# A decoder layer on one core: taking in a finished down-projection ahead of the gate product of the same step

## The chip, the core and the metric

The kernel runs on one core of a Trainium2 chip. The metric is the time of one execution in microseconds, as the device measures it. Three runs of the kernel before gave 1673.59, 1676.1 and 1677.09 us, so the median is 1676.1 us.

## The reference

The input x is 8 batches of 512 tokens by 512 channels, with a context of which the first 512 rows of 128 channels are used. Three blocks follow each other, each added to its own input:

```
x = x + dilated_attention(layernorm(x))
x = x + cross_attention(layernorm(x), ctx, Wq, Wkv_expand, Wout)
x = x + ffn(layernorm(x), w_gate, w_up, w_down)
...
gate = q_act(x) @ q_w(w_gate).T
up   = q_act(x) @ q_w(w_up).T
inter = silu(gate) * up
out  = q_act(inter) @ q_w(w_down).T
```

Here q_act and q_w round to a small float format with one power of two as scale for each block of 32 elements. The dilated attention has 16 heads of 32 channels in segments of 128 tokens, where each head sees every second token. The cross attention has 16 heads and is causal. The feed-forward block has 2048 inner channels.

## The kernel before, in words

The weights are quantised once at the start. Then the 8 batches go one after the other. For each batch there is a cross-attention stage of 16 units, and after it a feed-forward stage of 21 steps (P1_STEPS). The self-attention of the next batch is interleaved with the feed-forward steps of this one, so that the last batch has a feed-forward stage with nothing beside it. A batch has 4 tiles of 128 tokens (T), and a tile has 4 chunks of 512 inner channels, so steps 0 to 15 each treat one chunk (CHUNKS).

Every engine has its own order, written out by hand as a loop over the steps; the engines meet through semaphores. In step i of the feed-forward stage:

- TensorE multiplies chunk i by the gate and up weights (gate_up, line 1179) into two banks, "A" or "B" in turn; from step 4 on it does the down product of chunk i - 4 (down, line 1201) into bank "O", four chunks adding up to one tile; then it transposes the quantised chunk i - 3 (turn_inter, line 1190), and last comes its part of the self-attention (attend_tensor, lines 637, 645, 529, 655) or, from step 16 on, the transposes of the next batch's normalised tiles (turn_xn, line 1087) and its first projections (line 529).
- ScalarE takes silu of the gate half (line 993) and copies the transposed chunk i - 3 from PSUM (iq_t, line 1001); then it has its part of the self-attention, with an exp that needs another function table (line 619), and the normalisation for the cross attention (xn, line 522).
- VectorE multiplies up and silu (gated, line 836), takes the block maxima (810), cuts them to powers of two (813), makes scales (843) and their reciprocals (844). Then GpSimd scales the chunk (scale_inter, line 694), VectorE clips the chunk of the step before to fp8 (round_inter, line 806), and GpSimd scales that back (scale_back, line 694, which the profile shows as iq<-q,scale).
- VectorE's part of the self-attention is attend_vector: moments (498 to 500), normalisation (511), sum of the exponentials (576), reciprocals (578), the product with them (585), and the shift (516). After line 585 GpSimd adds the result to x (x_in, line 544).

The change is about take_down(t), line 850, with its one instruction at line 853. When the four chunks of a tile have been multiplied by the down weights, it adds bank "O" to the residual x_res, and so frees the bank for the next tile. It is done in steps 7, 11, 15 and 19. Down product 4t + 3, the last one of tile t, is issued by TensorE in step 4t + 7 right behind gate_up(4t + 7), and the first of tile t + 1 in step 4t + 8 waits until the bank is free:

```
until_freed(pe, ("interT", i))
if m == 0:
    until_free(pe, label)
```

keep_busy is a helper that puts a few matmuls without use into the order of TensorE where it would wait otherwise.

Of the kernel before, what the change touches and what calls it, by code (L numbers as in the profile page):

```python
# [106 lines left out]
def decoder_layer(nc, x, ctx_t, wq_t, wkv_t, wo_t, w_gate, w_up, w_down, out):  # L107
# [3 lines left out]
    T = N // P  # L111
# [15 lines left out]
    with es:  # L127
# [81 lines left out]
        def where(label):  # L209
            return SLOT[slot_of[label][0]]  # L210
# [9 lines left out]
        def until_filled(eng, label):  # L220
            s, k = slot_of[label]
            eng.wait_ge(filled[s], k + 1)
# [5 lines left out]
        def free(ins, label):  # L228
            ins.then_inc(freed[slot_of[label][0]], 1)
# [437 lines left out]
        with nc.Block() as block:  # L667
# [77 lines left out]
            def _(dve):  # L745
# [11 lines left out]
                def maxima(u, pr):  # L757
                    oc, qt = units[u]
                    until_filled(dve, ("scores2", oc, qt, pr))
                    dve.tensor_reduce(nmx2[:, u % UNITS, 2 * pr:2 * pr + 2],  # L760
                                      where(("scores2", oc, qt, pr))[:, :, 0:(qt + 1) * P], AX_X, ALU.max,
                                      negate=True).then_inc(S["nmx_ready"], 1)

                def take_probs(u, pr):
                    oc, qt = units[u]
                    m = (qt + 1) * P

                    hh = 2 * pr
                    label = ("probsT2", oc, qt, hh)
                    until_filled(dve, label)  # L770
                    if u and hh == 0:
                        until_values(dve, u - 1)
                    free(dve.tensor_copy(pt2[:, hh, 0:m], where(label)[:, 0, 0:m]), label)  # L773

                def recips(u):
                    oc, qt = units[u]
                    until_freed(dve, ("scores2", oc, qt, 0))
                    until_freed(dve, ("scores2", oc, qt, 1))
                    link(dve.reciprocal(rcp2[:, u % UNITS, :], sum2[:, u % UNITS, :]))
                    if u >= 2:  # L780
                        until_filled(dve, ("recipT", *units[u - 2]))
                    dve.tensor_copy(recip_x[:, u % 2, :].rearrange("p (h d) -> p h d", h=4),
                                    rcp2[:, u % UNITS, :].unsqueeze(2).to_broadcast([P, 4, HD])).then_inc(S["rx_ready"], 1)

                def take_out(oc):
                    until_filled(dve, ("outT", oc))
                    until_freed(dve, ("recipT", oc, LAST_QT))
                    free(dve.tensor_tensor(out_n[:, oc % OC, :], where(("outT", oc))[:, 0, :],  # L788
                                           recip_t[:], ALU.mult), ("outT", oc))

                def take_y(t):
                    label = ("y", t)
                    until_filled(dve, label)
                    if t >= T and t % T == 0:
                        dve.wait_ge(S["stored"], 2 * 16 * t)
                    free(dve.tensor_tensor(x_res[:, t % T, :], where(label)[:, 0, :], x_in[:, t % T, :], ALU.add), label)

                def moments3(t):
                    until_freed(dve, ("y", t))
                    moments_of(dve, link, x_res[:, t % T, :], 3, t)  # L800
# [14 lines left out]
                def quantise_x(t):  # L815
                    r = RING + t % 2
                    dve.wait_ge(S["rstd3_ready"], t + 1)
                    if t:
                        dve.wait_ge(S["q8x_ready"], t)
                    link(normalise(dve, x_f[:], x_res[:, t % T, :], 3, t))  # L820
                    powers_of(x_f[:], RING)
                    if t >= 2:

                        dve.wait_ge(S["xq_ready"], t - 1)
                    link(dve.tensor_scalar(scale6[:, r, :], top[:, RING, :], TINY, ACT_SHIFT, ALU.max, ALU.mult))
                    dve.reciprocal(rscale[:, RING, :], scale6[:, r, :]).then_inc(S["scale_x"], 1)

                def round_x(t):
                    dve.wait_ge(S["x_scaled"], t + 1)
                    clip(q8[:, RING + t % 2, :], x_f[:]).then_inc(S["q8x_ready"], 1)  # L830

                def gated(i):
                    label = ("gateup", i)
                    r = i % RING
                    dve.wait_ge(S["silu_ready"], i + 1)
                    free(dve.tensor_tensor(inter[:, r, :], where(label)[:, 1, :], silu[:, i % 2, :],  # L836
                                           ALU.mult), label)
                    until_freed(dve, label)
                    powers_of(inter[:, r, :], r)
                    if i >= RING:  # L840

                        dve.wait_ge(S["iq_ready"], i - RING + 1)
                    link(dve.tensor_scalar(scale6[:, r, :], top[:, r, :], TINY, ACT_SHIFT, ALU.max, ALU.mult))
                    dve.reciprocal(rscale[:, r, :], scale6[:, r, :]).then_inc(S["scales_ready"], 1)  # L844

                def round_inter(i):
                    dve.wait_ge(S["scaled_ready"], i + 1)
                    clip(q8[:, i % RING, :], inter[:, i % RING, :]).then_inc(S["q8_ready"], 1)

                def take_down(t):  # L850
                    label = ("down", t)
                    until_filled(dve, label)
                    free(dve.tensor_tensor(x_res[:, t % T, :], where(label)[:, 0, :], x_res[:, t % T, :],
                                           ALU.add), label)

                def head(b, i):
                    if i == 17:
                        low_xt2(b * T)
                        low_xt2(b * T + 1)
                    if i == 18:  # L860
                        low_xt2(b * T + 2)
                    if i == 19:
                        low_xt2(b * T + 3)
# [4 lines left out]
                for b in range(B):  # L868

                    first, end = b * UNITS, (b + 1) * UNITS  # L870
                    for pr in range(2):
                        maxima(first, pr)
                    for u in range(first, end):
                        oc, qt = units[u]
                        more = oc % OC + 1 < OC
                        if u + 1 < end:
                            maxima(u + 1, 0)
                        take_probs(u, 0)
                        recips(u)
                        if place[qt] == 0 and oc % OC:  # L880
                            take_out(oc - 1)
                        if u + 1 < end:
                            maxima(u + 1, 1)
                        take_probs(u, 1)
                    take_out((b + 1) * OC - 1)

                    last = b + 1 == B
                    take_y(b * T)
                    moments3(b * T)
                    take_y(b * T + 1)  # L890
                    quantise_x(b * T)
                    take_y(b * T + 2)
                    moments3(b * T + 1)
                    round_x(b * T)
                    if not last:
                        attend_vector(dve, link, b + 1, 0)
                    take_y(b * T + 3)
                    if not last:
                        attend_vector(dve, link, b + 1, 1)
                    for i in range(P1_STEPS):  # L900
                        if i < CHUNKS:
                            gated(b * CHUNKS + i)
                        if i % 4 == 3 and i > 4:
                            take_down(b * T + i // 4 - 1)
                        if 1 <= i <= CHUNKS:
                            round_inter(b * CHUNKS + i - 1)
                        if i in STATS_AT:
                            moments3(b * T + STATS_AT[i])
                        if i >= 2 and not last:
                            attend_vector(dve, link, b + 1, i)  # L910
                            head(b + 1, i)
                        if i % 4 == 0 and i // 4 + 1 < T:
                            quantise_x(b * T + i // 4 + 1)
                        if i % 4 == 1 and i // 4 + 1 < T:
                            round_x(b * T + i // 4 + 1)
# [380 lines left out]
```

## Time and profile before

| what | value |
|---|---|
| median of three runs | 1676.1 us |
| the profiled execution's own time | 1672.65 us |
| its span, from the first to the last instruction | 1670.9 us |
| TensorE (PE), matmuls | 1385.5 us busy, 83% |
| VectorE (DVE) | 1147.6 us busy, 69% |
| ScalarE (ACT) | 854.8 us busy, 51% |
| GpSimd (POOL) | 547.2 us busy, 33% |
| mean granted clock of TensorE | 0.971 of full speed |
| feed-forward stage of the first batch, 283 to 371 us | PE 72.22, DVE 73.13, ACT 42.58, POOL 54.11 us busy of 88.00 |
| line 836 (gate product) | 128 times, mean 677 ns |
| line 853 (taking in of a down-projection) | 32 times, median 628 ns |

The busy shares are means over stages with different bounds, so they don't say what one instruction's place is worth. For that the timeline of a stage has to be followed. PE is the matmul itself, PEld the loading of its stationary operand. A bracket behind a row of the timeline gives the idle time of the engine just before it, and who ended it.

### The profile page before, as it was taken

Reading aid. Unit: us, or ns where it says so; the run is one execution under the profiler, and the core shown is the slowest. Engines: PE = TensorE matmul, PEld = TensorE weight load, DVE = VectorE, ACT = ScalarE, POOL = GpSimd, SP = SyncE. Lnnn points to the kernel's source line nnn. Section 1 sums busy time; section 2 is a strip of 40 time slices with the busy share of each in tenths; the row PEclk is TensorE's granted clock in tenths of the full one; section 3 lists DMA queues with packets and bytes.
Section 4 is the critical chain, followed back from the end, with each engine's and each line's share of the span. In section 5 each row is a group of like instructions: output and inputs, shape, how many; then the busy total and the mean of one; then the engine's idle time right before and its main releaser. Section 6 shows DMA issues by size and latency. Waiting matters only on the chain.

```text
span 1670.9 us, 31184 instructions
## 1 busy us (share of the span) xinstructions
PE 1385.5 (83%) x11267; PEld 802.3 (48%) x11344; DVE 1147.6 (69%) x2475; ACT 854.8 (51%) x2098; POOL 547.2 (33%) x494
## 2 busy tenths in 40 slices
PE   1224899879988899889988899889988899889987
PEld 0113564445544555445544565445544564445533
DVE  8994456975578556975578556965588556965576
ACT  2542464456634564456635564456635564456622
POOL 6882001650046101650046101650046101650055
PEclk9999999999999999989999999989999999989999
DMA  5311000000010000000000001000010000000001
GB/s 196 112 57 39 1 2 26 7 14 14 2 27 14 20 1 27 7 18 10 2 26 14 20 1 26 7 20 7 2 26 14 20 2 26 7 20 2 2 0 26
DMA packets 25285, 36.07 MB, mean 22 GB/s; under 512 B 2480, under 2 KB 10672, under 8 KB 25136
## 3 DMA queue, kind: packets, MB, share of 16 engines
q1 hardware_dynamic: 25136, 34.09, 7.6%
q8 instruction: 93, 1.52, 0.4%
q14 instruction: 56, 0.46, 0.1%
HBM read 25.69 MB, written 8.39 MB: 20 GB/s over the span
## 4 chain that ended last, share of the span: by engine, by line
PE 41%; DVE 31%; ACT 11%; issue 6%; POOL 2%; DMA 0%; SPq 0%; ACTq 0%; POOLq 0%; DVEq 0%
PE psum L1101 9%; PE psum L1118 8%; PE psum L529 7%; DVE top L810 6%; PE psum L1139 4%; DVE inter L836 4%; PE psum L1155 4%; DVE q L806 3%; PE psum L1104 3%; ACT p L955 3%; DVE nmx L760 2%; ACT silu L993 2%; DVE top L813 2%; DVE x_f L511 2%; DVE tmp L585 2%
## 5 line engine op out<-in xcount | busy, mean ns | idle before, releaser
L760 DVE TENSOR_REDUCE nmx<-psum 128x2 f32<-128x1024 f32 (+3 forms) x256 | 210.7, 823 | 167.3 <-PE psum L1104 166.6
L506 POOL TENSOR_TENSOR rstd<-var_eps,minus_half 128x1 f32<-128x1 f32 x96 | 58.2, 610 | 795.3 <-DVE var_eps L500 795.1
L955 ACT ACTIVATE p<-psum,nmx 128x384 f32<-128x384 f32 (+3 forms) x512 | 266.2, 527 | 63.8 <-DVE nmx L760 42.8
L1118 PE MATMUL psum<-ident,p 128*128 128x128 f32 x1280 | 204.8, 281 | 12.7 <-ACT pt L979 6.9
L773 DVE COPY pt<-psum 128x512 f32<-128x512 f32 (+3 forms) x256 | 124.7, 487 | 129.1 <-PE psum L1118 127.5
L1101 PE MATMUL psum<-k_f,q_f 32*128 32x512 f32 (+3 forms) x1024 | 206.8, 480 | 5.8 <-ACT p L955 5.3
L1201 PE MATMUL psum<-wd_sb,iq_t 128*128 128x512 bf16 x483 | 147.9, 425 | 74.3 <-ACT iq_t L1001 44.6
L694 POOL TENSOR_TENSOR inter<-inter,rscale 128x512 f32<-128x512 f32 x128 | 140.1, 1094 | 184.9 <-DVE rscale L844 183.1
L1118 PEld LDWEIGHTS psum<-ident,p 128*128 128x128 f32 x1280 | 138.7, 140 | 53.6 <-issue 19.0
L979 ACT COPY pt<-psum 128x512 f32<-128x512 f32 (+3 forms) x256 | 109.3, 427 | 97.7 <-PE psum L1118 95.5
L694 POOL TENSOR_TENSOR iq<-q,scale 128x512 bf16<-128x512 fp8e4 x128 | 143.7, 1123 | 8.7 <-DVE q L806 8.7
L1179 PE MATMUL psum<-wg_sb,xq_t 128*128 128x512 bf16 x504 | 130.0, 380 | 19.2 <-DVE inter L836 19.2
L836 DVE TENSOR_TENSOR inter<-psum,silu 128x512 f32<-128x512 f32 x128 | 86.6, 677 | 68.2 <-ACT silu L993 66.6
L993 ACT ACTIVATE silu<-psum 128x512 f32<-128x512 f32 x128 | 76.0, 594 | 109.4 <-PE psum L1179 109.1
L1179 PE MATMUL psum<-wu_sb,xq_t 128*128 128x512 bf16 x510 | 131.1, 379 | 0.1
L1155 PE MATMUL psum<-wo_sb,xn 128*128 128x512 f32 x256 | 114.7, 596 | 6.5 <-DVE xn L788 6.5
L1201 PEld LDWEIGHTS psum<-wd_sb,iq_t 128*128 128x128 bf16 x512 | 49.7, 104 | 141.4 <-ACT iq_t L1001 57.2
L1001 ACT COPY iq_t<-psum 128x512 bf16<-128x512 bf16 x128 | 74.7, 583 | 83.1 <-PE psum L1190 83.1
L428 PE MATMUL psum<-ident_b,w_q 128*128 128x128 bf16 x192 | 26.3, 309 | 108.8 <-POOL w_q L335 104.8
L1101 PEld LDWEIGHTS psum<-k_f,q_f 32*128 32x128 f32 x1024 | 76.8, 183 | 61.7 <-issue 43.1
L955 ACT ACTIVATION_READ_ACCUMULATOR p<-psum,nmx 128x1 f32 x512 | 102.9, 201 | 0.0
L529 PE MATMUL psum<-x_t,wq_hl 128*128 128x512 f32 (+1 forms) x480 | 99.9, 357 | 0.5 <-ACT k_f L943 0.2
(104 smaller groups left out, 2436.0 us busy)
## 6 DMA issues: line engine op xcount, KB each, us to landing
x_in<-in_x_dram SPq DMA_DIRECT2D x32, 256.0 KB, 4.0
out_dram<-x_res SPq DMA_DIRECT2D x64, 128.0 KB, 2.4
w_raw<-in_w_gate_dram SPq DMA_DIRECT2D x16, 256.0 KB, 2.7
w_raw<-in_w_up_dram SPq DMA_DIRECT2D x16, 256.0 KB, 3.0
w_raw<-in_w_down_dram SPq DMA_DIRECT2D x16, 256.0 KB, 3.6
ctx_in<-in_ctx_t_dram SPq DMA_DIRECT2D x8, 256.0 KB, 2.9
wq_raw<-in_wq_t_dram SPq DMA_DIRECT2D x1, 1024.0 KB, 8.3
wo_sb<-in_wo_t_dram SPq DMA_DIRECT2D x1, 1024.0 KB, 10.0
```

Of the source, the lines that this page charges most:

```text
L529: last = pe.matmul(dst, w, x, start=(n == 0), stop=(stop and n == len(terms) - 1))
L694: pool.tensor_tensor(dst.rearrange("p (n k) -> p n k", k=BLOCK), src.rearrange("p (n k) -> p n k", k=BLOCK), scales.unsqueeze(2).to_broadc ...
L760: dve.tensor_reduce(nmx2[:, u % UNITS, 2 * pr:2 * pr + 2], where(("scores2", oc, qt, pr))[:, :, 0:(qt + 1) * P], AX_X, ALU.max, negate=Tru ...
L773: free(dve.tensor_copy(pt2[:, hh, 0:m], where(label)[:, 0, 0:m]), label)
L836: free(dve.tensor_tensor(inter[:, r, :], where(label)[:, 1, :], silu[:, i % 2, :], ALU.mult), label)
L955: ins = act.activation(p2[:, (4 * u + hh) % P2_RING, 0:m], where(label)[:, hh % 2, 0:m], ACT.Exp, bias=nmx2[:, u % UNITS, hh:hh + 1], accu ...
L993: act.activation(silu[:, i % 2, :], where(label)[:, 0, :], ACT.Silu).then_inc(S["silu_ready"], 1)
L1101: pe.matmul(where(label)[:, j, 0:m], q_f[rows, oc % 2, qt * P:(qt + 1) * P], k_f[rows, oc % 2, 0:m], start=True, stop=False)
L1118: last = pe.transpose(where(label)[:, 0, kt * P:(kt + 1) * P], p2[:, (4 * u + hh) % P2_RING, kt * P:(kt + 1) * P], ident[:])
L1155: last = pe.matmul(where(label)[:, 0, :], out_n[:, oc, t % T * P:(t % T + 1) * P], wo_sb[:, oc, :], start=(oc == 0), stop=(oc == OC - 1))
L1179: last = pe.matmul(where(label)[:, j, :], xq_t[:, t % 2, c * P:(c + 1) * P], w[:, c, m * CH:(m + 1) * CH], start=(c == 0), stop=(c == C - 1))
L1201: last = pe.matmul(where(label)[:, 0, :], iq_t[:, i % RING, j * P:(j + 1) * P], wd_sb[:, 4 * m + j, :], start=(m == 0 and j == 0), stop=(m ...
```

## The change

In VectorE's order of a feed-forward step, take_down moves from behind gated to before it. In step 19 there is no gated, so nothing changes there. The orders of TensorE, ScalarE, GpSimd and SyncE stay as they are, and no instruction is added or taken out.

```
                     for i in range(P1_STEPS):
+                        if i % 4 == 3 and i > 4:
+                            take_down(b * T + i // 4 - 1)
                         if i < CHUNKS:
                             gated(b * CHUNKS + i)
-                        if i % 4 == 3 and i > 4:
-                            take_down(b * T + i // 4 - 1)
                         if 1 <= i <= CHUNKS:
                             round_inter(b * CHUNKS + i - 1)
```

VectorE's order in step 7 of a batch's feed-forward stage (step 11 has the same rows), before; inter is the chunk, q its fp8 form, xn the normalised tile of the self-attention:

```order
L836 TENSOR_TENSOR inter<-psum,silu 128x512
L810 TENSOR_REDUCE top<-inter 128x16
L813 TENSOR_SCALAR top<-top 128x16
L843 TENSOR_SCALAR scale<-top 128x16
L844 RECIPROCAL rscale<-scale 128x16
L853 TENSOR_TENSOR x_res<-psum,x_res 128x512
L806 TENSOR_SCALAR q<-inter 128x512
L511 TENSOR_SCALAR xn<-x_in,moments,rstd 128x512
L576 TENSOR_REDUCE sum<-e 128x8
```

and now:

```order
L853 TENSOR_TENSOR x_res<-psum,x_res 128x512
L836 TENSOR_TENSOR inter<-psum,silu 128x512
L810 TENSOR_REDUCE top<-inter 128x16
L813 TENSOR_SCALAR top<-top 128x16
L843 TENSOR_SCALAR scale<-top 128x16
L844 RECIPROCAL rscale<-scale 128x16
L806 TENSOR_SCALAR q<-inter 128x512
L511 TENSOR_SCALAR xn<-x_in,moments,rstd 128x512
L576 TENSOR_REDUCE sum<-e 128x8
```

Line 853 has moved over five rows, and the clip (806) now stands right behind the reciprocal (844).

VectorE's order in step 15, now; before, line 853 stood between lines 844 and 806 here too:

```order
L806 TENSOR_SCALAR q<-inter 128x512
L853 TENSOR_TENSOR x_res<-psum,x_res 128x512
L836 TENSOR_TENSOR inter<-psum,silu 128x512
L810 TENSOR_REDUCE top<-inter 128x16
L813 TENSOR_SCALAR top<-top 128x16
L843 TENSOR_SCALAR scale<-top 128x16
L844 RECIPROCAL rscale<-scale 128x16
L806 TENSOR_SCALAR q<-inter 128x512
L576 TENSOR_REDUCE sum<-e 128x8
L578 RECIPROCAL rcp<-sum 128x8
L585 TENSOR_TENSOR tmp<-psum,rcp 64x8x32 x2
```

The first row belongs to step 14. Behind the clip comes the sum directly, as there is no normalisation (511) in step 15.

## Rows read from the trace of the kernel before

**Rows 1.** The chain that ended last, shares of the span by engine.

```profile
PE 41%; DVE 31%; ACT 11%; issue 6%; POOL 2%; DMA 0%; SPq 0%; ACTq 0%; POOLq 0%; DVEq 0%
```

**Rows 2.** Waits by pair: us in total, times, longest us.

```profile
PE psum L1201 <- DVE x_res L853: 28.5, 10, 3.4
DVE x_res L853 <- PE psum L1201: 17.3, 8, 7.1
```

**Rows 3.** Timeline, fourth batch, step 7: start us, us, engine, line.

```profile
880.73 1.52 PE L1201 MATMUL psum<-wd_sb,iq_t 128*128 128x512 bf16 x4 [2.52 <-ACT iq_t L1001]
...
884.48 0.15 DVE L500 TENSOR_SCALAR var_eps<-moments 128x1 f32<-128x1 f32 x1
884.77 0.69 DVE L836 TENSOR_TENSOR inter<-psum,silu 128x512 f32<-128x512 f32 x1
...
886.80 0.63 DVE L853 TENSOR_TENSOR x_res<-psum,x_res 128x512 f32<-128x512 f32 x1
886.96 1.05 POOL L694 TENSOR_TENSOR inter<-inter,rscale 128x512 f32<-128x512 f32 x1 [1.41 <-DVE rscale L844]
887.35 0.95 DVE L806 TENSOR_SCALAR q<-inter 128x512 fp8e4<-128x512 f32 x1
888.22 0.54 DVE L511 TENSOR_SCALAR xn<-x_in,moments,rstd 128x512 f32<-128x512 f32 x1
888.67 0.68 DVE L576 TENSOR_REDUCE sum<-e 128x8 f32<-128x512 f32 x1
```

**Rows 4.** Timeline, first batch, step 3, which has no taking-in.

```profile
303.83 0.36 DVE L806 TENSOR_SCALAR q<-inter 128x512 fp8e4<-128x512 f32 x1
304.00 1.10 POOL L694 TENSOR_TENSOR inter<-inter,rscale 128x512 f32<-128x512 f32 x1 [1.19 <-DVE rscale L844]
304.11 1.26 DVE L511 TENSOR_SCALAR xn<-x_in,moments,rstd 128x512 f32<-128x512 f32 x1
305.30 0.67 DVE L576 TENSOR_REDUCE sum<-e 128x8 f32<-128x512 f32 x1
```

**Rows 5.** Timeline, step 11 of the first and of the fourth batch.

```profile
338.99 1.04 PE L1201 MATMUL psum<-wd_sb,iq_t 128*128 128x512 bf16 x4 [2.53 <-ACT iq_t L1001]
...
901.54 1.85 PE L1201 MATMUL psum<-wd_sb,iq_t 128*128 128x512 bf16 x4 [2.52 <-ACT iq_t L1001]
...
905.58 0.69 DVE L836 TENSOR_TENSOR inter<-psum,silu 128x512 f32<-128x512 f32 x1 [1.14 <-ACT silu L993]
```

**Rows 6.** Timeline, fourth batch, steps 15 and 16.

```profile
919.80 1.04 PE L1201 MATMUL psum<-wd_sb,iq_t 128*128 128x512 bf16 x4 [0.76 <-ACT iq_t L1001]
...
923.71 0.58 ACT L1001 COPY iq_t<-psum 128x512 bf16<-128x512 bf16 x1
923.85 0.69 DVE L836 TENSOR_TENSOR inter<-psum,silu 128x512 f32<-128x512 f32 x1 [2.15 <-ACT silu L993]
...
926.42 0.95 DVE L806 TENSOR_SCALAR q<-inter 128x512 fp8e4<-128x512 f32 x1
...
927.03 1.49 PE L1201 MATMUL psum<-wd_sb,iq_t 128*128 128x512 bf16 x3 [3.43 <-DVE x_res L853]
...
928.24 0.86 DVE L585 TENSOR_TENSOR tmp<-psum,rcp 64x256 f32<-64x256 f32 x2
```

**Rows 7.** Timeline, fourth batch, steps 17 to 19.

```profile
932.47 0.16 DVE L516 SCALAR_TENSOR_TENSOR shift<-moments,rstd 128x1 f32<-128x1 f32 x1 [0.66 <-POOL rstd L506]
...
933.39 0.82 ACT L522 ACTIVATE xn<-x_in,shift,rstd 128x512 f32<-128x512 f32 x1
...
936.48 3.49 PE L529 MATMUL psum<-x_t,wq_hl 128*128 128x256 f32 x24
```

**Rows 8.** One stretch: its bounds, length, PE busy (count), granted clock, DMA.

```profile
925.50:932.30 6.80, 5.07 (x19) 0.50 0.19 42
```

**Rows 9.** Timeline, last batch, step 15.

```profile
1655.08 1.03 PE L1201 MATMUL psum<-wd_sb,iq_t 128*128 128x512 bf16 x4
...
1655.91 0.69 DVE L836 TENSOR_TENSOR inter<-psum,silu 128x512 f32<-128x512 f32 x1 [0.41 <-ACT silu L993]
```

More of the change, by code:

```diff
@@ L900, in _ @@
                     for i in range(P1_STEPS):
+                        if i % 4 == 3 and i > 4:
+                            take_down(b * T + i // 4 - 1)
                         if i < CHUNKS:
                             gated(b * CHUNKS + i)
-                        if i % 4 == 3 and i > 4:
-                            take_down(b * T + i // 4 - 1)
                         if 1 <= i <= CHUNKS:
```

## The prediction

> **What bounds the kernel now.** I read the chain of waits first, then the waits by pair, then the timeline of one batch (the fourth) step by step, and last the granted clock. The chain runs through TensorE for 41% of the span and through VectorE for 31% [rows 1], so neither engine alone sets the time: they hand it to each other, and a stretch has to be looked up for its own bound. The waits by pair name the two places where the moved instruction matters: TensorE waits 28.5 us in 10 places for the taking-in of a down-projection (line 853), and VectorE waits 17.3 us in 8 places for a finished one [rows 2]. Seven of the ten waits are one and the same, 3.43 us long, once in each of the first seven batches [rows 6]: step 16's down product needs the one bank that take_down(2) frees, and take_down(2) stands behind the gate product of step 15. The other three, 28.5 - 7 x 3.43 = 4.5 us, lie in the last batch. The eight waits of VectorE are those of step 19, which the change doesn't touch, since there is no gate product there.
>
> From step 7 to step 11 VectorE has next to no idle time; from step 11 on it waits for ScalarE's silu, 1.14 us in step 11 [rows 5] and 2.15 us in step 15 [rows 6]. These waits are the cover that the moved instruction can use.
>
> **The change, step 7 (7 batches).** One instruction of 0.63 us goes from behind the five instructions of the gate product to before them. Its input is ready: the down product started at 880.73 and took 1.52 us, to 882.25 [rows 3]. VectorE is free from 884.63 (884.48 + 0.15) and the gate product starts at 884.77, so the take-in hides 0.14 us. A take-in holds up the next instruction by 0.55 us (886.80 to 887.35), so the gate product starts at 884.63 + 0.55 = 885.18. From its start to the instruction behind its reciprocal it is 2.03 us (884.77 to 886.80): the clip of step 6 starts at 887.21.
>
> Here the neighbours change their cost. The clip (line 806) takes 0.95 us behind the take-in, since GpSimd's scaling started at 886.96 and ran for 1.05 us; it ends 0.3 us after that [rows 3]. In step 3, with no take-in between reciprocal and clip, the clip takes 0.36 us, GpSimd starts behind it, and then the normalisation (line 511) is the one that waits: 1.26 us instead of 0.54 [rows 4]. From the clip's start to the sum (line 576) that is 1.47 us. So the sum starts at 887.21 + 1.47 = 888.68, against 888.67 now: step 7 costs **0.0 us**. The take-in was a filler under GpSimd's transfer, and moving it exposes the normalisation. By the Trainium skill (SBUF — State Buffer, "Who interferes with whom") a VectorE instruction with one input in SBUF doesn't contend with GpSimd, while a tensor_scalar may take the shared ports and then one of the two blocks fully. The rows agree (0.95 against 0.36 for one and the same clip). Had the clip's 0.95 been its own cost, step 7 would gain 0.14 and step 11 0.55 us.
>
> **Step 11.** The down product is done at 901.54 + 1.85 = 903.39, and VectorE stands idle for 1.14 us before the gate product at 905.58 [rows 5]: the whole take-in hides there. The gate product stays, and the sum comes at 905.58 + 2.03 + 1.47 = 909.08 instead of 905.58 + 3.90 (884.77 to 888.67, the same instructions) = 909.48. **0.40 us** gained. VectorE is busy without a wait up to the shift of step 13, on which ScalarE's queue (normalisation, silu, two table loads, silu) hangs, so this carries to the gate product of step 15.
>
> **Step 15.** The down product is done at 920.84, and 2.15 us of idle time cover the take-in [rows 6]. The gate product starts at 923.85 - 0.40 = 923.45, its clip at 925.48. There is no normalisation here, so the clip is free of its wait at no price: next start after 0.28 us (303.83 to 304.11, rows 4) instead of 0.87 (887.35 to 888.22, rows 3). The product with the reciprocals (line 585) is now 1.82 us behind the clip (926.42 to 928.24) and comes at 925.48 + 1.82 - 0.59 = 926.71, against 928.24: **1.53 us** earlier. TensorE's down product of step 16 no longer waits for the bank but for ScalarE's copy (923.71 + 0.58 - 0.40 = 923.89) and starts near 923.95 instead of 927.03. Of these 3.1 us only 1.53 count at first, since the transposes for the next batch wait for line 585.
>
> **The tail up to the next batch's first projection.** Stats, rstd and shift follow line 585 through GpSimd, and give the shift at 932.47 - 1.53 = 930.94 [rows 7]. What else moves is the clock: it is at half (1.2 of 2.4 GHz) from 925.5 to 932.3, with 5.07 us of matmuls in it [rows 8], behind the long idle time. Three values: (a) the same half-clock stretch now lies over more work, at most 6.5 us of it: (6.5 - 5.07)/2 = 0.7 us given back, 0.8 gained; (b) the clock costs what it costs now: 1.53; (c) no fall: TensorE keeps ahead, and the last normalisation can follow the shift near 931.24 (0.14 us behind its end at 931.10, an estimate), against 933.39 [rows 7], 2.15 us, which then passes through ScalarE's copies to the projection at 936.48. The longest idle time left in the tail is about 2.1 us (down product and transposes of step 16 done near 925.4, line 585 done near 927.6). A wait of 2.53 us once left the clock up (1.04 us for four matmuls), another of 2.52 us did not (1.85 us) [rows 5]. So I take a value between (b) and (c), **1.8 us a batch**: 7 x 1.8 = 12.6 us.
>
> By the Trainium skill (TensorE: Matmul & The Clock Gate, "HAM oscillation — how this bites in real kernels") an array left waiting long enough falls to the slow clock and does its next burst there; by that rule alone the broken-up wait would give case (c). Rows 8 agree on the fall, and nothing here shows the split wait.
>
> **Last batch.** There is no self-attention beside it and VectorE has no idle time in steps 7 and 11; the take-in costs there what it cost, but its bank is free one gate product earlier. The bounds are 4.5 us (all three waits gone) and 1.8 (two clips freed at 0.59 each, and 0.6 of the rest). In step 15 there is a new wait: the down product is done at 1655.08 + 1.03 = 1656.11, and the gate product starts at 1655.91 now [rows 9], so the take-in holds it back by 0.2 + 0.55 = 0.75 us, and with it the last scaling of GpSimd. I take 4.5 - 0.75 - 0.5 for GpSimd's queue = **3.2 us**.
>
> **Sum.** 12.6 + 3.2 = 15.8 us. The profiled execution took 1672.65 us (span 1670.9) and would take 1656.9; the median of the three runs is 1676.1, 3.45 above it, and gives **1660.3**. A measurement of this kernel can tell about 0.2%, 3.4 us, from no change.
>
> **Rivals.**
> 1. Full clock in all seven tails, case (c) with 3.7 us in the last batch: 7 x 2.15 + 3.7 = 18.8, 1657.3. For it speaks that the idle time is broken up; against it the fall behind a wait of 2.52 us. 0.23.
> 2. The slow clock takes part of the gain back, case (a) with 1.8 in the last batch: 7 x 0.8 + 1.8 = 7.4, 1668.7. For it: batches shorten by 1.5 us and the fall comes at another point of each. 0.14.
> 3. The gain of step 15 ends in another wait, so that only step 11's 0.4 us is left (the last batch's end has no cover and may keep little): 7 x 0.4 = 2.8, 1673.3. Against it: VectorE, GpSimd and ScalarE all hang on line 585 there, and all go earlier. 0.09.
> 4. Slower: VectorE works in order, and a take-in ahead of the gate product waits for the down product with the gate product, its scales and a clip queued behind, and GpSimd's scaling and TensorE's bank behind these. The slack is 2.4 us in step 7 (882.25 to 884.63), 2.2 in step 11 (903.39 to 905.58) and 3.0 in step 15 (920.84 to 923.85). If the down products came 3 us later than in the trace, the gate products would be held 0.6, 1.4 and 0.5 us, 2.5 in all, against the gain of 1.8: 7 x 0.7 = 4.9, 1681.0. It decides from about 2.5 us of lateness; nothing ahead of a down product moves later, which speaks against. 0.05.
>
> That the change doesn't do what it says is excluded by the order of VectorE's instructions: 24 take-ins move, no other engine's order does.
>
> **How the numbers follow.** The forecast itself has 0.49. Faster by over 0.2% (below 1672.7) are the forecast and rivals 1 and 2: 0.86. Within 0.2% is rival 3: 0.09, slower is rival 4: 0.05. The range takes in rivals 1 and 2 with 1.5 us below and none above for the spread of medians: 1655.8 to 1668.7; rivals 3 and 4 are left out.
>
> **What would show it.** TensorE's wait of 3.43 us for line 853 gone in the first seven batches, and 1 to 2 us at most left of the 28.5; the clip behind the gate product of steps 7, 11 and 15 at 0.36 us and the normalisation at 1.26; VectorE's wait in step 11 down from 1.14 to about 0.5 us; line 585 of step 15 some 1.5 us earlier against line 853 of step 7; the period from batch to batch down by 1.5 to 2.2. Wrong it would be if line 853 showed waits for TensorE beyond the eight of step 19 and the one of the last batch, or if the period fell by less than 0.8 us.

## The result and the profile after

| | kernel before | changed kernel |
|---|---|---|
| median, 20 runs each | 1676.34 us | 1669.72 us |
| lowest and highest run | 1672.24, 1678.83 | 1661.9, 1676.54 |
| ratio to before, 95% interval | | 0.9964 [0.9951, 0.9977] |
| profiled execution, its span, granted clock | 1672.65, 1670.9 us, 0.971 | 1665.66, 1663.9 us, 0.978 |
| PE, DVE, ACT, POOL busy | see above | 1380.1, 1147.7, 854.6, 545.4 us |

The change gains 6.0 us by the ratio (3.9 to 8.2), where 15.8 was forecast. It is faster, as forecast, but by less than half of it, and its runs spread over 14.6 us where those of before spread over 6.6. Disturbed runs, one of e2 (3813.63 us) and one of e11 (2760.53 us) below, are left out of every median and ratio.

The chain that ended last and the waits by pair (us in total, times, longest) of the changed kernel, which answer to [rows 1, 2]:

```profile
PE 43%; DVE 27%; ACT 9%; issue 7%; POOL 5%; DMA 0%; SPq 0%; ACTq 0%; POOLq 0%; DVEq 0%
```

```profile
PE psum L1201 <- ACT iq_t L1001: 48.0, 39, 2.5
...
DVE x_res L853 <- PE psum L1201: 18.2, 9, 5.2
PE psum L1087 <- DVE tmp L585: 18.2, 8, 2.6
```

TensorE no longer waits for line 853 at all: the 28.5 us in ten places are gone. VectorE's share of the chain fell from 31 to 27%. VectorE waits in a ninth place for a down product, beside the eight of step 19. What TensorE now waits for in the tail is line 585 of step 15 (seven waits of 2.41 to 2.64 us; the eighth, of 1.02, is ahead of the first batch).

The timeline of the changed kernel's fourth batch, steps 7, 11, 15 and 16, answers to [rows 3, 5, 6]. This batch starts 0.54 us later than in the trace of before (838.82 against 838.28, at the first addition of its output projection, line 796):

```profile
885.00 0.15 DVE L500 TENSOR_SCALAR var_eps<-moments 128x1 f32<-128x1 f32 x1
885.08 0.68 DVE L853 TENSOR_TENSOR x_res<-psum,x_res 128x512 f32<-128x512 f32 x1
885.67 0.68 DVE L836 TENSOR_TENSOR inter<-psum,silu 128x512 f32<-128x512 f32 x1
...
887.70 0.36 DVE L806 TENSOR_SCALAR q<-inter 128x512 fp8e4<-128x512 f32 x1
...
887.86 1.10 POOL L694 TENSOR_TENSOR inter<-inter,rscale 128x512 f32<-128x512 f32 x1 [1.78 <-DVE rscale L844]
887.98 1.26 DVE L511 TENSOR_SCALAR xn<-x_in,moments,rstd 128x512 f32<-128x512 f32 x1
...
889.16 0.67 DVE L576 TENSOR_REDUCE sum<-e 128x8 f32<-128x512 f32 x1
...
906.06 0.69 DVE L836 TENSOR_TENSOR inter<-psum,silu 128x512 f32<-128x512 f32 x1 [0.54 <-ACT silu L993]
...
921.68 0.68 DVE L853 TENSOR_TENSOR x_res<-psum,x_res 128x512 f32<-128x512 f32 x1
...
923.91 0.69 DVE L836 TENSOR_TENSOR inter<-psum,silu 128x512 f32<-128x512 f32 x1 [1.55 <-ACT silu L993]
...
924.63 0.81 PE L1201 MATMUL psum<-wd_sb,iq_t 128*128 128x512 bf16 x3 [0.96 <-ACT iq_t L1001]
...
925.94 0.36 DVE L806 TENSOR_SCALAR q<-inter 128x512 fp8e4<-128x512 f32 x1
...
927.16 0.86 DVE L585 TENSOR_TENSOR tmp<-psum,rcp 64x256 f32<-64x256 f32 x2
...
928.08 1.16 PE L1087 MATMUL psum<-ident,xn 128*128 128x128 f32 x8 [2.41 <-DVE tmp L585]
...
929.02 1.91 PE L1201 MATMUL psum<-wd_sb,iq_t 128*128 128x512 bf16 x4
```

In step 7 the clip takes 0.36 us instead of 0.95 and the normalisation 1.26 instead of 0.54, as forecast. In step 11 VectorE's wait is 0.54 instead of 1.14. In step 16 the first transposes wait for line 585, and the down product behind them runs at half clock (1.91 us for four matmuls).

A fall is a stretch in which the granted clock of TensorE is at half (1.2 of 2.4 GHz). With all times in us counted from the batch's first addition (line 796), the starts of the gate product in steps 8, 12 and 15, of line 585 of step 15, of the next batch's query projection (line 529), and the time from one first addition to the next (the period) are:

| batches | step 8 | step 12 | step 15 | line 585 | projection | to the next | clock at half from (for) |
|---|---|---|---|---|---|---|---|
| before, 3 to 7 | 52.23 to 52.28 | 73.04 to 73.08 | 85.57 to 85.60 | 89.96 to 89.99 | 98.13 to 98.30 | 187.59 to 187.73 | 43 (3.4), 63 (3.4), 87 (6.8) |
| after, 1, 4, 6 | 52.2 | 72.6 | 85.1 | 88.4 | 96.7 to 96.8 | 186.15 to 186.24 | 42 (3.4), 63 (3.4), 90 (3.4) |
| after, 3, 5, 7 | 52.8 | 73.2 | 85.8 | 89.0 | 96.4 to 96.5 | 185.86 to 185.92 | 44 (6.8) |
| after, 2 | 52.96 | 73.37 | 85.90 | 89.38 | 98.55 | 187.98 | 44 (6.8), 89 (6.8) |

In the trace of before the clock falls at the same three places in every batch from the second on (the first has no fall in step 11 and a period of 187.33 us); in the changed kernel the falls wander. Four stretches of the changed kernel answer to [rows 8] (bounds, length, busy time and count of PE, PEld, DVE, ACT and POOL, granted clock, DMA share, GB/s): steps 7 and 8 of the third batch, the same steps of the fourth, the tail of the fourth and the tail of the third.

```profile
696.90:703.70 6.80, 6.34 (x45) 4.09 (x47) 6.52 (x17) 3.98 (x7) 4.87 (x6) 0.50 0.20 42
884.60:891.40 6.80, 6.75 (x64) 3.76 (x65) 6.48 (x16) 3.38 (x7) 4.12 (x6) 1.00 0.18 39
...
929.00:932.40 3.40, 3.40 (x15) 2.23 (x13) 1.99 (x6) 1.85 (x4) 2.16 (x3) 0.50 0.02 5
742.80:749.60 6.80, 5.98 (x40) 3.95 (x41) 3.60 (x8) 4.41 (x8) 3.13 (x4) 1.00 0.01 2
```

The timeline of the third batch, step 8 and tail:

```profile
702.68 1.53 PE L1179 MATMUL psum<-wg_sb,xq_t 128*128 128x512 bf16 x4
...
705.11 0.60 ACT L993 ACTIVATE silu<-psum 128x512 f32<-128x512 f32 x1 [3.31 <-PE psum L1179]
...
705.74 0.69 DVE L836 TENSOR_TENSOR inter<-psum,silu 128x512 f32<-128x512 f32 x1 [0.68 <-ACT silu L993]
...
742.84 1.09 PE L1087 MATMUL psum<-ident,xn 128*128 128x128 f32 x8 [2.41 <-DVE tmp L585]
743.77 1.03 PE L1201 MATMUL psum<-wd_sb,iq_t 128*128 128x512 bf16 x4
```

At half clock the gate matmuls of step 8 take 1.53 us instead of 1.03 and VectorE, which hadn't waited there, waits 0.68 us for silu: the batch is 0.65 us late from step 8 on. Its tail, behind the same wait of 2.41 us as the fourth batch's, then keeps the full clock. Against the trace of before, the seven batches took 1304.25 us instead of 1313.36 (9.1 less), the last one 76.94 instead of 77.78 (0.84 less; a last batch is counted here from its first addition to the start of its last taking-in), and what lies ahead of the first addition 278.68 instead of 275.72 (2.96 more): 7.0 us in the span. The last of these isn't the change's: the other traces of this study have 275.8 to 279.6 us there, and the kernel before itself 279.58 in its second trace (e8). It is also nearly the 3.45 us by which the profiled execution of before lay below its median.

### The profile page after: what moved, and what is told of

It is laid out like the page before. It is cut to its first block, busy times and chain, and to the rows that moved or that the text cites. A ratio compares the mean times of both kernels' runs of the same rounds, so it can differ in the third digit from the quotient of the medians.

```text
span 1663.9 us, 31184 instructions
## 1 busy us (share of the span) xinstructions
PE 1380.1 (83%) x11267; PEld 800.4 (48%) x11344; DVE 1147.7 (69%) x2475; ACT 854.6 (51%) x2098; POOL 545.4 (33%) x494
## 3 DMA queue, kind: packets, MB, share of 16 engines
q8 instruction: 93, 1.52, 0.4%
## 4 chain that ended last, share of the span: by engine, by line
PE 43%; DVE 27%; ACT 9%; issue 7%; POOL 5%; DMA 0%; SPq 0%; ACTq 0%; POOLq 0%; DVEq 0%
PE psum L1101 9%; PE psum L1118 8%; PE psum L529 8%; DVE top L810 5%; PE psum L1139 4%; PE psum L1155 4%; DVE inter L836 3%; PE psum L1104 3%; ACT p L955 3%; DVE nmx L760 2%; DVE q L806 2%; DVE stats L498 2%; DVE x_f L511 2%; PE psum L1179 2%; DVE top L813 2%
## 5 line engine op out<-in xcount | busy, mean ns | idle before, releaser
L1118 PE MATMUL psum<-ident,p 128*128 128x128 f32 x1280 | 204.9, 281 | 12.7 <-ACT pt L979 6.9
L1201 PE MATMUL psum<-wd_sb,iq_t 128*128 128x512 bf16 x483 | 138.4, 402 | 49.2 <-ACT iq_t L1001 48.0
```

Of the source, the lines that this page charges most:

```text
L1118: last = pe.transpose(where(label)[:, 0, kt * P:(kt + 1) * P], p2[:, (4 * u + hh) % P2_RING, kt * P:(kt + 1) * P], ident[:])
L1201: last = pe.matmul(where(label)[:, 0, :], iq_t[:, i % RING, j * P:(j + 1) * P], wd_sb[:, 4 * m + j, :], start=(m == 0 and j == 0), stop=(m ...
```

## The experiments

Each ratio is to the kernel before, run on the same chip beside it: e1 to e4 on one chip, e5 to e8 on a second, e9 to e11 on a third. Kernels of different chips are compared by these ratios.

| label | median us (runs) | ratio, 95% interval |
|---|---|---|
| e1_only7 | 1675.39 (12) | 0.9995 [0.9985, 1.0005] |
| e2_only11 | 1675.79 (10) | 1.0001 [0.9992, 1.001] |
| e3_only15 | 1669.69 (5) | 0.9967 [0.9954, 0.998] |
| e4_after_again | 1672.57 (11) | 0.997 [0.9956, 0.9984] |
| e5_before_busy | 1670.77 (5) | 0.9968 [0.9956, 0.998] |
| e6_after_busy | 1661.66 (5) | 0.9911 [0.9898, 0.9924] |
| e7_no_last15 | 1670.89 (12) | 0.9966 [0.9943, 0.9989] |
| e8_before_again | 1676.77 (8) | 1.0002 [0.9992, 1.0012] |
| e9_after_full | 1655.34 (4) | 0.9879 [0.9864, 0.9894] |
| e10_before_full | 1668.6 (5) | 0.9958 [0.9945, 0.997] |
| e11_after_full_lastold | 1655.97 (3) | 0.9893 [0.9878, 0.9908] |

**One step at a time.** e1, e2 and e3 take the early order in one step alone (of all eight batches), e4 is the changed kernel once more:

```
+                        early = i == 7          # 11 in e2, 15 in e3
+                        if early and i % 4 == 3 and i > 4:
+                            take_down(b * T + i // 4 - 1)
                         if i < CHUNKS:
                             gated(b * CHUNKS + i)
-                        if i % 4 == 3 and i > 4:
+                        if not early and i % 4 == 3 and i > 4:
                             take_down(b * T + i // 4 - 1)
```

> Only the take-in of step 7 goes ahead of the gate product. Theory A (the orders cost what the rows say, and the clock's phase adds its own): the gate product of step 7 starts 0.4 us later and the one of step 8 at the same time as before (52.2 us after the stage's first VectorE add) in every batch in which TensorE is at full clock there, so no change: within 3 us of the kernel before. Theory B (the moved instruction of step 7 is itself what costs the missing gain): the gate product of step 8 is 0.6 us or more later in all seven batches, the median 4 us or more slower.

Measured: no difference. In the trace, step 7's gate product starts 0.37 us later than before, and step 8's 0.03 to 0.05 earlier in five of the seven batches (in the sixth, with a fall twice as long there, and in the seventh it is 0.14 to 0.17 later). Otherwise the falls stay at the places of before, and the batches keep 187.5 to 187.8 us. The term of step 7 was right.

> Only the take-in of step 11 is moved. Theory A: it hides under VectorE's wait for silu, the gate product of step 12 comes 5.33 instead of 5.73 us behind that of step 11, and 0.4 us a batch stays: 2 to 4 us faster. Theory B says nothing other for this step. If the 0.4 us is lost before the projection of the next batch, the tail behind line 585 of step 15 will be longer by as much.

Measured: no difference, where 2 to 4 us were expected, though the step does what was forecast: from the gate product of step 11 to that of step 12 it is 5.33 us instead of 5.73 in six of the seven batches. Four of the seven batches give that back and more to a fall at another place: at step 8 in the first (0.53 us), at step 12 in the second (6.50 us from gate product to gate product, and a period of 189.79), and ahead of the stage in the third and the sixth (0.88 and 0.81).

> Only the take-in of step 15 is moved. Theory A: line 585 of step 15 is 1.1 us earlier in each of seven batches, and the tail behind it takes 7.4 us (no fall of the clock) to 9.2 us (long fall) instead of 8.2, so 1 us a batch on average and nearly nothing in the last batch: 6 to 9 us faster. Theory B: it keeps the whole gain that the full change lost, 9 to 12 us faster.

Measured: 5.5 us gained (3.4 to 7.7), a little under the 6 to 9 expected and, within the noise, as much as the whole change gains. Line 585 comes 1.15 us earlier where no fall delays it; the batches take 186.37 to 187.63 us. In its trace the last batch, for which nearly nothing was expected, takes 76.19 us instead of 77.78; why wasn't followed.

> The changed kernel once more, for other phases of the clock. Theory A: the times from a stage's first add to line 585 of step 15 fall into two kinds, 88.4 us where the granted clock is full when the gate and up product of step 8 runs and 89.0 to 89.4 where it is half; the mean over seven batches differs from the first profile's. Theory B: the same times in every batch. Median 5 to 8 us faster than before.

Measured: 5.0 us gained. The two kinds are there, line 585 at 88.36 to 88.42 us in three batches and at 88.93 and 89.00 in two, but the others have 88.60 and, with a fall at step 12, 89.68; the periods are 185.79 to 186.54 us. Its runs order themselves by the granted clock: the three fastest, 1665.54 to 1666.78 us, have 0.977 to 0.981, the other eight, 1668.33 to 1676.47, have 0.971 to 0.973. The 20 runs of the first comparison do the same: the 12 below 1671 us have 0.975 to 0.980, the 8 above 0.972 to 0.976. No single period stands for the kernel. The profiled execution is the fastest of them:

```profile
core 0: 1663.8 us, clock 0.980
```

**The clock held up.** If the falls take the gain, then with TensorE kept busy the change must show its full size. The fill is made of matmuls with a stationary tile of zeros, which add nothing to an open sum, or write to a bank ahead of its use. e5 puts them into the kernel before, e6 into the changed one:

```
+    pe.matmul(where(("down", i // 4))[:, 0, :], zero_b[:], wd_sb[:, 0, :], start=False, stop=False)
...
+                        if b + 1 < B and i in (7, 11):
+                            add_zeros(b * CHUNKS + i - INTER_LAG - 1, 10)
+                        if b + 1 < B and i == 16:
+                            keep_busy(("xT2", (b + 1) * T + 1), 13)   # e6: 3
                         if INTER_LAG < i <= CHUNKS + INTER_LAG:
                             down(b * CHUNKS + i - INTER_LAG - 1)
...
+                        if b + 1 < B and i == 16:                     # e6 alone
+                            add_zeros(b * CHUNKS + 12, 8)
```

> The kernel before, with TensorE kept at work in its long waits of the first seven batches: 10 products with a zero matrix added to the open sum of the down product in the waits of steps 7 and 11, and 13 idle products into a free bank in the wait for the take-in in step 16. The output stays the same. Theory A (the clock's falls take the gain): the tail from line 585 of step 15 to the projection takes 7.4 us instead of 8.2, the gate product of step 8 stays at 52.2: 7 x 0.8 = 5.6 us faster than before, and a spread of the runs under 5 us. Theory B (the step's order costs, the clock doesn't matter): within 2 us of before.

Measured: the fill alone gives the kernel before 5.4 us, and its runs spread over 2.2 us. From line 585 to the projection it is 7.43 us instead of 8.24.

> The changed kernel with the same products in steps 7 and 11, and 3 + 8 in the two waits of step 16. Theory A: no fall in these places, so every batch has the gate product of step 8 at 52.2, line 585 of step 15 at 88.4 and the projection at 95.8: 102.4 - 100.0 = 2.4 us a batch against the kernel before, about 1 for the last batch: 16 to 19 us faster than before (1658 to 1660), and 10 to 12 faster than the kernel before with the same products. Theory B: as the changed kernel, 5 to 8 us faster than before.

Measured: 14.9 us in all (12.7 to 17.1), where Theory A had 16 to 19; 0.9911/0.9968 = 0.9943, so with the same fill the change is worth 9.6 us, with some 3 us of noise either way (an estimate from the two intervals). This pair alone doesn't set it apart from 6.0: the two traces have 1308.91 - 1302.50 = 6.4 us between their first seven batches, and the profiled execution of e6 (1665.07 us) is the slowest of its five. The projection comes 2.35 us earlier than in the kernel before, but three batches are still late by a fall around their first addition (0.7 to 1.1 us each).

**The last batch and the spread.** e7 is the changed kernel with step 15 of the last batch as before (early = not (last and i == 15)), e8 the kernel before once more.

> The changed kernel, but in the last batch the take-in of step 15 stays behind the gate product. My account of the last batch: the take-in ahead holds the gate product by 0.7 us and its scaling and clip with it, while the bank is needed no earlier than the copy for the down product, so that what the move wins (2.4 us of TensorE's wait) it partly loses at the end. If the hold is the larger part, this is 0.5 to 1 us faster than the changed kernel, otherwise 1 to 2 us slower; either may be hidden in the spread of the changed kernel, so the trace of the last batch decides.

Measured: the same as the changed kernel; what the last batch is worth can't be told from this comparison, whose interval is 7.7 us wide. Its trace shows the hold: with step 12's gate product at 59.05 us of the last batch in both, the one of step 15 is at 67.49 here and at 68.33 in e4, 0.84 us later with the early order. The end of the batch can't be compared, since here the clock is at half for 14.8 us of it. The trace also shows the spread. Its profiled execution (1677.46 us) lies near the upper end of its runs (1662.64 to 1680.12), and its first seven batches are those of the changed kernel: together 1312.46 us, only 0.9 less than before. From the fourth batch on the clock falls in the output projection ahead of the stage, where neither the trace of before nor the first one of the changed kernel shows a fall. The cores view, and the stretch ahead of the fifth batch (bounds, length, TensorE's busy time and count, granted clock, DMA share, GB/s):

```profile
core 0: 1675.7 us, clock 0.972
```

```profile
1024.70:1028.00 3.30, 3.30 (x5) 0.50 0.00 0
```

Four batches start their stage 0.7 to 1.1 us late by this (the gate product of step 0 is at 14.79 to 15.23 us instead of 14.10) and take 187.97 to 189.21 us. The twelve runs lie in two groups, six at 1662.64 to 1667.1 us with a granted clock of 0.975 to 0.982 and six at 1674.69 to 1680.12 with 0.968 to 0.973.

> The kernel before once more, for its trace. Theory A: the falls of the clock come at the same three places of every batch (steps 7 and 11, and the tail), whatever the execution, so all batches take 187.6 to 187.8 us and line 585 of step 15 is at 90.0 in each. If they came at changing places as in the changed kernel, batches would differ by 1 us or more, and the loss would not be one of the change.

Measured: the same time (1.0002), but not the same places in every batch. The first batch has a long fall at step 8 and takes 189.44 us, the second one has a fall ahead of the stage and takes 187.84, the third has none in step 11; from the fourth on the three places of before are back, and from the third on the periods are 187.32 to 187.75. So in both traces of it the order of before draws its falls back to fixed places; what makes it do so isn't settled.

**The remaining falls filled.** e9 adds to e6 what the remaining falls of its trace ask for: zero products ahead of the last output projection of every batch, and idle matmuls in the last batch. e10 is the kernel before with the same, e11 is e9 with the last batch in the order of before (early = not last).

```
+                    for _ in range(3):
+                        pe.matmul(where(("y", b * T))[:, 0, :], zero_b[:], wd_sb[:, 0, :], start=False, stop=False)
                     for t in range(T):
                         output(b * T + t, range(0 if t else OC - 1, OC))
...
+                            if i in (8, 12) and b + 1 == B:
+                                idle(3)
...
+                        if i >= 16 and b + 1 == B:
+                            idle(3)
...
+                        if i in (7, 11) and b + 1 == B:
+                            idle(4)
```

> The changed kernel with the filling products of the run before, plus three products with zeros in the wait ahead of the output projection of every batch, and idle products into a free bank in the waits of the last batch (4 in steps 7 and 11, 3 at the head of steps 8, 12 and 16 to 20). Theory A: the falls that were left (ahead of the stage, 0.75 to 1.1 us in three of seven batches, and in step 11 of the last batch, about 1.2 us) go too: another 2 to 4 us, 1657.5 to 1659.5. If the products lie in nobody's way but the falls stay, 1661.7 as before; if they delay TensorE's own work, slower than 1661.7.

Measured: 20.3 us below the kernel before (17.8 to 22.8), 1655.34 us, the fastest kernel of this study (with e11 inside its noise). By the ratios it is 5.4 us ahead of e6, where 2 to 4 were expected. Four falls of 3.4 us are left in the seven batches; the one at step 12 of the sixth costs 0.5 us. Granted clock, one tail (the line numbers of VectorE are 2 higher here and those of TensorE 12; the zero products are line 1086) and the last batch:

```profile
core 0: 1656.4 us, clock 0.996
```

```profile
922.19 1.89 PE L1086 MATMUL psum<-wd_sb,zero_b 128*128 128x512 bf16 x8
...
924.77 1.09 PE L1099 MATMUL psum<-ident,xn 128*128 128x128 f32 x8 [0.68 <-DVE tmp L587]
925.70 1.03 PE L1213 MATMUL psum<-wd_sb,iq_t 128*128 128x512 bf16 x4
...
1643.27 0.69 DVE L855 TENSOR_TENSOR x_res<-psum,x_res 128x512 f32<-128x512 f32 x1 [0.65 <-PE psum L1213]
...
1647.20 1.25 DVE L808 TENSOR_SCALAR q<-inter 128x512 fp8e4<-128x512 f32 x1 [0.93 <-POOL inter L696]
...
1652.39 0.69 DVE L855 TENSOR_TENSOR x_res<-psum,x_res 128x512 f32<-128x512 f32 x1 [3.94 <-PE psum L1213]
```

TensorE's wait for line 585 is 0.68 us instead of 2.41, and the down product behind it takes 1.03 us, not 1.91. The periods are 185.26 to 185.74 us, the last batch 75.16.

> The kernel before with the same filling products (13 in its one long wait of step 16). Theory A: with the clock full in both, the change is worth what the orders say: 0.41 us in step 11 and 1.1 us in step 15 of seven batches, 10.6 us, and 0 to 1.5 us in the last batch, so this one is 10 to 12 us slower than the changed kernel with the same products: 1668 to 1670. Theory B (the orders themselves give back part of the gain): 5 to 8 us slower than it.

Measured: 7.0 us below the kernel before (5.0 to 9.2), so the falls cost that kernel about as much. The gate products of steps 8 and 12 start where they did without the fill (52.24 and 73.05 us); only the tail is shorter, 7.43 us instead of 8.24. Its periods are 186.80 to 187.07 us, its last batch 76.52. Against e9: 0.9879/0.9958 = 0.9921, 13.3 us, with some 3.3 us of noise either way (an estimate from the two intervals). By the traces it is 1308.03 - 1297.87 = 10.2 us in the seven batches, 1.45 a batch, and 1.36 in the last: 11.5 us. Its clock and its last batch:

```profile
core 0: 1666.6 us, clock 0.997
```

```profile
1654.97 0.63 DVE L855 TENSOR_TENSOR x_res<-psum,x_res 128x512 f32<-128x512 f32 x1
1655.52 1.28 DVE L808 TENSOR_SCALAR q<-inter 128x512 fp8e4<-128x512 f32 x2
...
1662.62 0.69 DVE L855 TENSOR_TENSOR x_res<-psum,x_res 128x512 f32<-128x512 f32 x1 [5.82 <-PE psum L1213]
```

> As the changed kernel with the filling products, but the last batch keeps the order of before. It tells what the move is worth in the last batch at a steady clock. My prediction said 3.2 us there; the traces at a changing clock say 0.8 gained to 0.3 lost. Theory A by the order: the gate product of step 15 comes 0.9 us earlier by steps 7 and 11 but is held 0.7 us by the take-in, and GpSimd's last three scalings follow it: 0.5 to 1.5 us slower than with the new order.

Measured: 2.3 us above e9 by the ratios, whose intervals overlap (the medians differ by 0.6); in the traces the last batch takes 76.52 us, as in e10, against 75.16. So by the traces 1.36 us is what the early order is worth in the last batch at a steady clock.

## Why the prediction was wrong

**The orders' part held.** Step 7: forecast 0.0, measured 0.03 to 0.05 earlier at step 8. Step 11: forecast 0.40, measured 5.73 - 5.33 = 0.40. Line 585 of step 15: forecast 1.53 earlier, measured 89.96 - 88.34 = 1.62 in the fourth batch. The swap of the clip's and the normalisation's prices is there to 0.01 us. One reading was incomplete: between steps 7 and 11 VectorE does wait, 1.02 us for silu in step 10 (gate product at 901.04 in the fourth batch), so that wait too would have taken up a small shift of step 7. The yardstick "against line 853 of step 7" was badly chosen, since that instruction itself moves 2.3 us; the first addition of the batch is the better zero.

**The tail.** In the changed kernel line 585 to the projection is 7.43 us with no fall, 8.33 to 8.37 with one of 3.4 us, and 9.17 with one of 6.8; in the kernel before, with 6.8 us, it grows from 7.93 in the first batch to 8.31 in the seventh, as the fall begins later. Case (b) came in three of seven batches, and case (c), the full clock, in three (96.46 - 89.03 = 7.43); the second batch did worse than (a), with its projection at 98.55, no earlier than before. By the Trainium skill (TensorE: Matmul & The Clock Gate, "HAM oscillation — how this bites in real kernels") the broken-up wait had to give (c) everywhere. The trace agrees in the third batch and not in the fourth: the wait ahead of the transposes is 2.41 us in both, and only the fourth fell, at 929.0. One wait's length didn't decide it; what came before in the batch differed: the third had had its long fall in steps 7 and 8.

**The step that failed** is "1.8 us a batch: 7 x 1.8 = 12.6". It let the clock change in the tail alone and took it as constant elsewhere, from one profiled execution whose batches are nearly alike. Instead the seven batches gained 9.1, 10.4 and 0.9 us in the three traces of this order, since the falls of the other places moved too. The falls at steps 7 and 11 were there to be seen: four matmuls of a down product took 1.52 and 1.85 us instead of 1.04 [rows 3, 5]. They cost next to nothing in the order of before: e10, where the fill takes them away, has the gate products of steps 8 and 12 at the same times. One of them, in the stretches of the kernel before (fourth batch, step 7):

```profile
881.00:884.30 3.30, 3.30 (x15) 1.76 (x15) 3.09 (x10) 3.26 (x5) 1.98 (x3) 0.52 0.00 0
```

In the changed kernel they move to places where someone waits: 0.6 to 0.8 us at step 8, 1.1 at step 12 (e4), 0.7 to 1.1 ahead of the stage (e7). In its first trace six of the seven batches gain 1.1 to 1.9 us and the second loses 0.35; in e7 the last four of the seven lose 0.2 to 1.5. The three sums, 9.1, 10.4 (e4) and 0.9 us (e7), are all against the same 1313.36. e9 and e10 are the test that the clock is the cause and not a wait elsewhere: the same move is worth 6.0 us (3.9 to 8.2) with the clock left alone and 13.3 (10.0 to 16.6) with it held up in both kernels. Falls cost the changed kernel about 14 us (0.9964 to 0.9879) against 7 in the kernel before.

The clock is not the whole shortfall of 15.8 - 6.0 = 9.8 us. With it held up the traces give 11.5: so about 5.5 us went to the falls (7.3 by the ratio of e9 to e10, 13.3), 12.6 - 10.2 = 2.4 is in the 1.8 a batch, which was 1.45 even then, and 1.8 in the last batch.

**The last batch** was mis-sized: 3.2 forecast, 1.36 at a steady clock, and between 0.8 gained (76.94) and 0.3 lost (e4, 78.10) with the clock left alone. The three waits of 4.5 us in all (1.34, 0.74 and 2.39 us in steps 8, 12 and 16) are gone, but the forecast counted them as if each lay on the path. From e10 to e9 the gate product of step 8 gains 0.53 us and that of step 12 0.84, and of this only 0.19 is left at step 15. That hold, 0.84 - 0.19 = 0.65 us (0.84 between e7 and e4), is what the forecast set at 0.75; too large was the 4.5 from which it was taken. The changed kernel's last batch (this answers to [rows 9]):

```profile
1649.49 0.69 DVE L853 TENSOR_TENSOR x_res<-psum,x_res 128x512 f32<-128x512 f32 x1 [0.65 <-PE psum L1201]
1650.10 0.68 DVE L836 TENSOR_TENSOR inter<-psum,silu 128x512 f32<-128x512 f32 x1
...
1653.42 1.25 DVE L806 TENSOR_SCALAR q<-inter 128x512 fp8e4<-128x512 f32 x1 [0.93 <-POOL inter L694]
1654.54 0.38 PE L1190 MATMUL psum<-ident_b,iq 128*128 128x128 bf16 x4 [1.21 <-POOL iq L694]
```

The taking-in waits 0.65 us for the down product with the gate product queued behind it, the last clip runs under GpSimd's scaling (1.25 us), and TensorE waits 1.21 us for GpSimd. That these account for the rest wasn't tried by itself.

**The rivals.** Rival 1's clock came only with the fill. Then (e9) the periods are about 2.4 us shorter than before and the time 20.3 us, near its 18.8 and its 1657.3; but 7.0 of these are to be had without the change (e10). Rival 2 (the slow clock takes back a part, and the fall comes at another point of each batch) is nearest: 1668.7 against 1669.72, though its 0.8 a batch was worked out for the tail alone, so that the nearness is partly luck. Rival 3's wait isn't there: the early order of step 15 alone gains 5.5 us (e3). Of rival 4, the held-back gate product occurs in step 15 of the last batch alone.

**Open:** how often each pattern of falls occurs, why the order of before returns to its three places and the changed one doesn't, and how much of the 14 us belongs to each place. That the history of a batch decides where the next fall comes is suggested by the traces, not shown.

## What to carry to other kernels

Where the granted clock is below 1 in a trace, list every stretch at half clock in every repetition of the loop before costing a move, and ask of each who would wait if it came a few microseconds earlier or later. A move that frees waits can also move the falls; price it at a steady clock, and take a gain at a changing clock only from several executions, for one profiled execution here showed 10 us and another 1. If a gain falls short while the moved instructions land where the sum has them, fill TensorE's idle time with matmuls without use in both kernels and compare again.

## What the runs showed of the hardware that was not expected

- The same instructions in another order on one engine widened the spread of 20 runs from 6.6 to 14.6 us; with the clock held up it was 2 to 5 us (e5, e6, e9, e10, of four or five runs each, a number that by itself makes a spread smaller).
- Behind one and the same wait of 2.41 us of TensorE the clock stayed at full in one batch and fell to half in the next.
- A VectorE tensor_scalar on 16 elements per partition (line 813) takes 0.17 us, but 0.58 in several places under a running operation of GpSimd, with which it ends (at 1636.99 and 1636.96 us in the rows below). Timeline of the changed kernel's last batch:

```profile
1635.92 1.04 POOL L694 TENSOR_TENSOR xq<-q,scale 128x512 bf16<-128x512 fp8e4 x1
...
1636.41 0.58 DVE L813 TENSOR_SCALAR top<-top 128x16 int32<-128x16 int32 x1
...
1639.71 0.17 DVE L813 TENSOR_SCALAR top<-top 128x16 int32<-128x16 int32 x1
```

  So a small instruction between reduction and reciprocal can be held up too, not only the wide clips.
